# An attention and feed-forward kernel on eight cores: the projection in column groups, earlier folds of proj, and another order of copies

### What is the reference?

```python
Q = x @ WQ.T + bQ
K = tile((x @ WK.T + bK), 4)      # 512 columns, tiled to 2048
V = tile((x @ WV.T + bV), 4)
scores = where(causal, -inf, Q @ K.T)
attn = softmax(scores) / sqrt(128)
x = layernorm(x + (attn @ V) @ proj)
g = (x @ gate_w.T) * gate_s       # 2048 -> 5632
u = (x @ up_w.T) * up_s
out = (silu(g) * u) @ down_w.T * down_s
x = layernorm(x + out)
```

### Which lines change?

The projection of a tile is split into four calls of one column group each, with the bank as an argument; two stand between scores and values, two inside values (or before and inside a feed-forward unit). The exponential becomes a call of its own, and turn_x1 of the tile before is put ahead of it. The folds of proj begin in chunk 5, use three staging buffers until nine pieces are staged, and each piece goes to the buffer just folded. Transposes rotate over three banks. Query tile 5 is copied out of its chunk as tile 4 was, and q_tile and q_turn of tiles 4 and 5 move. Tiles 5 and 4 get y1 buffers of their own, and load_xq of the first two tiles stands before the last values of chunk 7. The gate of the load of chunk 1 is a later piece. Left out below are bookkeeping lines, and in norm_a the renaming of the index.

```diff
--- before.py
+++ after.py
@@ -127,12 +127,12 @@
     wv = sb("wv", [CT, DQ], BF16, 64)
     wqs = sb("wqs", [CT, DQ], BF16, 152)
     xown = sb("xown", [CT, 512], BF16, 16)
-    xown4 = sb("xown4", [CT, 128], BF16, 192)
+    xown4 = [sb("xown4", [CT, 128], BF16, 192), sb("xown5", [CT, 128], BF16, 196)]
     xch = [sb("xch0", [CT, 512], BF16, 32), sb("xch1", [CT, 512], BF16, 48)]
     stg = [sb("stg%d" % i, [4, 512], F32, 168 + 8 * i) for i in range(3)]
     pjs = sb("pjs", [4, D], BF16, 128)
     qT = sb("qT", [4, NQ], BF16, 144)
-    qn = [sb("qn0", [DQ], BF16, 205), sb("qn1", [DQ], BF16, 196)]
+    qn = sb("qn", [DQ], BF16, 205)
 
     LSC = [sb("lsc0", [4, 512], F32, 32), sb("lsc1", [3, 512], F32, 40)]
     LPP = [sb("lpp0", [4, 512], BF16, 184), sb("lpp1", [3, 512], BF16, 188)]
@@ -142,7 +142,7 @@
     UPP = sb("upp", [8, 512], BF16, 184)
     UZN = sb("uzn", [512], BF16, 78)
     x1b = sb("x1b", [D], BF16, 74)
-    y1 = [sb("y10", [D], F32, 168), sb("y11", [D], F32, 176)]
+    y1 = [sb("y1%d" % i, [D], F32, kb) for i, kb in enumerate((168, 176, 152, 160))]
     pt = [sb("pt%d" % i, [4, 128], BF16, 192 + i) for i in range(4)]
     zT = [sb("zT%d" % i, [4, 128], BF16, 196 + i) for i in range(4)]
 
@@ -212,7 +212,7 @@
         load_piece(wk, wkd, lo, hi, "wk%d" % p, t_wk)
         load_piece(xch[0], xT[0], lo, hi, "xa%d" % p, t_x[0])
         load_piece(wv, wvd, lo, hi, "wv%d" % p, t_wv)
-    load_x(1, [t_x[0][10]])
+    load_x(1, [t_x[0][12]])
 
 
...
@@ -245,38 +245,42 @@
                   [tl])
         t_stg[b] = table[i] = P.ve(
             lambda e: e.tensor_add(dst, stg[b][:, 0, :], stg[b][:, 1, :]), [t1])
+        return b
 
     n_wq = n_pj = 0
 
-    def stage_wq(gate=None):
+    def stage_wq(b, gate=None):
         nonlocal n_wq
         i = n_wq
         n_wq += 1
-        stage(wqd[i], t_wq, i, wqs[:, i, :], (i + 1) % 3, gate)
-
-    def stage_pj():
+        stage(wqd[i], t_wq, i, wqs[:, i, :], b, gate)
+
+    def stage_pj(b):
         nonlocal n_pj
         i = n_pj
         n_pj += 1
         g, c = i // 4, i % 4
-        stage(prd[g, c], t_pj, i, pjs[:, g, c * 512:(c + 1) * 512], i % 2)
+        stage(prd[g, c], t_pj, i, pjs[:, g, c * 512:(c + 1) * 512], b)
 
     def folds_wq(n):
         for _ in range(n):
-            fold()
+            b = fold()
             if n_wq < CT:
-                stage_wq()
+                stage_wq(b)
+            else:
+                stage_pj(b)
 
     def folds_pj(n):
         for _ in range(n):
-            fold()
-            if n_pj < 16:
-                stage_pj()
+            b = fold()
+
+            if n_pj < 16 and not (b == 2 and n_pj >= 9):
+                stage_pj(b)
 
 
     t_kT = [[None] * 4 for _ in range(NT)]
     t_vv = [None] * 32
-    t_own = [None] * 5
+    t_own = [None] * 6
     t_qT = [None] * NT
     t_kv = [None] * NT
 
...
@@ -351,34 +355,37 @@
             t_qT[i] = t_qT[0]
 
     t_qn = [None] * NT
+    t_qn_free = None
     t_bqb = None
 
     def q_tile(i, bk):
-        src = xown4[:] if i == 4 else xch[i % 2][:, :, 0:128]
+        src = xown4[i - 4][:] if i < 6 else xch[i % 2][:, :, 0:128]
         for ct in range(CT):
             tm = P.pe(lambda e, ct=ct: e.matmul(
                 bank[bk][:], src[:, ct, :], wqs[:, ct, :],
                 start=(ct == 0), stop=(ct == CT - 1)),
-                [bf[bk], t_wq[CT - 1], t_own[4]] if ct == 0 else (), ct == CT - 1)
-        if i > 4:
+                [bf[bk], t_wq[CT - 1], t_own[5]] if ct == 0 else (), ct == CT - 1)
+        if i > 5:
...
-        t_qn[i] = bf[bk] = P.ve(lambda e: e.tensor_add(qn[i % 2][:], bank[bk][:], bqb[:]),
-                                [tm, t_bqb, t_qT[i - 2]])
+        t_qn[i] = bf[bk] = P.ve(lambda e: e.tensor_add(qn[:], bank[bk][:], bqb[:]),
+                                [tm, t_bqb, t_qn_free])
 
     def q_turn(i, bk):
+        nonlocal t_qn_free
         for dq in range(4):
             tm = P.pe(lambda e, dq=dq: e.transpose(
-                bankb[bk][:, dq * 128:(dq + 1) * 128], qn[i % 2][:, dq * 128:(dq + 1) * 128],
+                bankb[bk][:, dq * 128:(dq + 1) * 128], qn[:, dq * 128:(dq + 1) * 128],
                 idb[:]), [bf[bk], t_qn[i], t_c["idb"]] if dq == 0 else (), dq == 3)
+        t_qn_free = tm
         t_qT[i] = bf[bk] = P.se(lambda e: e.activation(
             out=qT[:, :, i * 128:(i + 1) * 128],
             in_=bankb[bk][:, 0:512].rearrange("p (d t) -> p d t", d=4), func=AF.Copy), [tm])
 
     kv_first()
-    stage_wq(t_x[1][15])
-    stage_wq()
+    stage_wq(1, t_x[1][15])
+    stage_wq(2)
     for j in range(1, 7):
-        load_x(j + 1, [t_kv[j - 1], t_own[j - 1] if j - 1 <= 4 else None])
+        load_x(j + 1, [t_kv[j - 1], t_own[j - 1]])
         if j == 1:
             k_outer(j)
         else:
@@ -386,35 +393,36 @@
                 k_group(j, dq, dq)
                 if j == 6 and dq == 0:
                     q_turn(5, 6)
+                    q_tile(4, 4)
+                if j == 6 and dq == 1:
                     q_turn(4, 7)
+        if j == 6:
+            folds_pj(2)
         for sv in range(4):
             v_group(j, sv, 4 + sv)
-        if j <= 4:
+        if j <= 5:
             own_copy(j)
         if j == 1:
             t = P.ve(lambda e: e.tensor_add(stg[0][:, 0:2, :], stg[0][:, 0:2, :], stg[0][:, 2:4, :]),
                      [t_c["bqr"]])
             t_bqb = t_stg[0] = P.ve(
                 lambda e: e.tensor_add(bqb[:], stg[0][:, 0, :], stg[0][:, 1, :]), [t])
-            stage_wq()
+            stage_wq(0)
         if j < 5:
             folds_wq([0, 3, 4, 4, 5][j])
-        if j == 4:
-            stage_pj()
-            stage_pj()
         if j == 5:
+            folds_pj(3)
             q_batch()
-            q_tile(5, 4)
-            q_tile(4, 5)
-            folds_pj(4)
+            q_tile(5, 5)
+            folds_pj(3)
         if j == 6:
-            folds_pj(4)
+            folds_pj(2)
 
 
     order = [3, 2, 1, 0, 7, 6, 5, 4]
     place = {i: m for m, i in enumerate(order)}
-    S_BANKS, T_BANKS, Z_BANK, PJ_BANKS = [2, 3], [4, 5], 6, [7, 6]
-    ns = nt = npj = npt = 0
+    S_BANKS, T_BANKS, Z_BANK = [2, 3], [4, 5, 7], 6
+    ns = nt = npt = 0
...
@@ -439,10 +449,13 @@
     def pp_of(i):
         return (UPP, "u") if i > 3 else (LPP[(3 - i) % 2], (3 - i) % 2)
 
+    buf1 = [0, 1, 0, 1, 0, 1, 2, 3]
+
     def load_xq(m):
-        i = order[m]
-        t_xq[i] = P.dma("sync", lambda e: e.dma_start(out=y1[m % 2][:], in_=xq[i]), "xq%d" % (m % 2),
-                        [t_st1[order[m - 2]], t_x1b[order[m - 2]]] if m >= 2 else t_stg[0:2])
+        i, b = order[m], buf1[m]
+        w = [t_st1[order[m - 2]], t_x1b[order[m - 2]]] if 2 <= m < 6 else ([t_stg[b]] if m < 2 else [t_exp[4][-1]])
+        t_xq[i] = P.dma("sync", lambda e: e.dma_start(out=y1[b][:], in_=xq[i]), "xq%d" % b,
+                        [t for t in w if t is not None])
 
     def scores(i):
         nonlocal ns
@@ -464,8 +477,13 @@
                 op0=OP.mult, op1=OP.max, accum_out=mx[:, b, c:c + 1]), [tm, t_sc.get(key)])
         tn = P.ve(lambda e: e.tensor_reduce(
             nmx[:, i:i + 1], mx[:, b, 0:i + 1], axis=AX.X, op=OP.max, negate=True), [tv])
-
+        t_nm[i] = tn
+
+    def softmax(i):
+
+        buf, key = sc_of(i)
         pb, pkey = pp_of(i)
+        tn = t_nm[i]
         n = i + 1
         cuts = [(0, (n + 1) // 2, 0), ((n + 1) // 2, n, 1)] if n > 2 else [(0, n, 0)]
         te = []
...
-    def project(i):
-        nonlocal npj
-        b = place[i] % 2
+    def reciprocal(i):
         if i > 1:
             t1 = P.ve(lambda e: e.tensor_scalar(
                 out=rec[:, i:i + 1], in0=sm[:, i, 0:1], scalar1=sm[:, i, 1:2], scalar2=RSQ,
@@ -541,47 +557,53 @@
             t1 = P.ve(lambda e: e.tensor_scalar(
                 out=rec[:, i:i + 1], in0=sm[:, i, 0:1], scalar1=RSQ, scalar2=None,
                 op0=OP.mult), [t_exp[i][-1]])
-        t_rec = P.ve(lambda e: e.reciprocal(rec[:, i:i + 1], rec[:, i:i + 1]), [t1])
-        for c in range(4):
-            pb = PJ_BANKS[npj % 2]
-            npj += 1
-            for d in range(4):
-                tm = P.pe(lambda e, c=c, d=d, pb=pb: e.matmul(
-                    bank[pb][:], zT[i % 4][:, d, :], pjs[:, d, c * 512:(c + 1) * 512],
-                    start=(d == 0), stop=(d == 3)),
-                    [bf[pb], t_zTr[i], t_pj[15]] if d == 0 else (), d == 3)
-            ty = bf[pb] = P.ve(lambda e, c=c, pb=pb: e.scalar_tensor_tensor(
-                out=y1[b][:, c * 512:(c + 1) * 512], in0=bank[pb][:], scalar=rec[:, i:i + 1],
-                in1=y1[b][:, c * 512:(c + 1) * 512], op0=OP.mult, op1=OP.add),
-                [tm, t_rec, t_xq[i]])
-            ts = P.ve(lambda e, c=c: e.bn_stats(out=st[:, b, c, :], in_=y1[b][:, c * 512:(c + 1) * 512]),
-                      [ty])
+        t_rec[i] = P.ve(lambda e: e.reciprocal(rec[:, i:i + 1], rec[:, i:i + 1]), [t1])
+
+    def project(i, c, pb):
+
+        b, h = buf1[place[i]], place[i] % 2
```

(146 more changed lines are left out.)

### Where does the old version spend its time?

How to read it: one execution, slowest core, us unless ns; L and a number is a source line. 1 busy time by engine, 2 the same in 40 slices (tenths; PEclk the granted TensorE clock), 3 DMA queues, 4 the chain that set the end, 5 groups by cost and what they waited for, 6 DMA issues and landing times.

```text
span 1402.0 us, 14886 instructions; the slowest of 8 cores (1388.1 to 1402.0 us)
## 1 busy us (share of the span) xinstructions
PE 1304.4 (93%) x6120; PEld 588.7 (42%) x6120; DVE 331.7 (24%) x527; ACT 170.3 (12%) x251; POOL 78.9 (6%) x149
## 2 busy tenths in 40 slices
PE   5799999796777799999999999999999999999997
PEld 1344444342333344444444444444444444444433
DVE  0023422445454531111111111111111003040435
ACT  0110001122333430000110000000000000000000
POOL 4100000000000000000010000000000000000000
PEclk9899999998899999999999999999999999999999
DMA  9889976528321716434488443434330646465543
GB/s 134 137 195 234 241 184 153 207 90 179 113 99 61 197 44 120 90 63 92 86 136 145 80 79 73 85 66 90 61 60 0 137 78 138 79 119 104 94 154 151
DMA packets 35330, 162.93 MB, mean 116 GB/s; under 512 B 4160, under 2 KB 5056, under 8 KB 22208
## 3 DMA queue, kind: packets, MB, share of 16 engines
q0 software_dynamic: 20880, 92.28, 38.8%
q1 hardware_dynamic: 14384, 69.69, 14.4%
HBM read 237.46 MB, written 16.78 MB: 181 GB/s over the span
## 4 chain that ended last, share of the span: by engine, by line
PE 82%; DMA 9%; DVE 3%; issue 2%; ACT 1%; POOL 1%; DVEq 0%; ACTq 0%; SPq 0%; POOLq 0%
PE pb L621 42%; PE pb L773 21%; PE pb L298 6%; PE pb L293 6%; DMA wv<-wvd 3%; PE pb L508 2%; DMA xch<-xT 2%; DMA y<-xq 2%; PE pb L455 1%; DVE y L553 1%; PE pb L342 1%; DMA x1fd<-y 1%; DMA stg<-prd 1%; PE pb L359 1%; PE pb L487 1%
## 5 line engine op out<-in xcount | busy, mean ns | idle before, releaser
L621 PE MATMUL pb<-x1T,gu 128*128 128x512 bf16 x2816 | 609.6, 379 | 2.8 <-DVE x1T L597 2.8
L621 PEld LDWEIGHTS pb<-x1T,gu 128*128 128x128 bf16 x2816 | 275.7, 98 | 335.8 <-issue 5.2
L773 PE MATMUL pb<-dT,hT 128*128 128x512 bf16 x1408 | 306.1, 380 | 3.4 <-DMA dT<-dnd 3.0
L773 PEld LDWEIGHTS pb<-dT,hT 128*128 128x128 bf16 x1408 | 138.0, 98 | 171.3 <-issue 6.6
L639 DVE SCALAR_TENSOR_TENSOR hT<-pb,usc,sil 128x512 bf16<-128x512 f32 x88 | 66.0, 750 | 517.0 <-PE pb L621 517.0
L293 PE MATMUL pb<-xch,wk 128*128 128x512 bf16 x512 | 118.9, 387 | 15.4 <-DMA xch<-xT 14.9
L298 PE MATMUL pb<-wv,xch 128*128 128x512 bf16 x512 | 118.5, 388 | 9.1 <-DMA wv<-wvd 9.1
L633 ACT ACTIVATE sil<-pb,gsc 128x512 f32<-128x512 f32 x88 | 60.5, 687 | 512.9 <-PE pb L621 512.8
L293 PEld LDWEIGHTS pb<-xch,wk 128*128 128x128 bf16 x512 | 49.9, 99 | 80.1 <-issue 24.5
L298 PEld LDWEIGHTS pb<-wv,xch 128*128 128x128 bf16 x512 | 50.3, 99 | 73.7 <-issue 17.7
L794 DVE SCALAR_TENSOR_TENSOR y<-pb,dsb 128x512 f32<-128x512 f32 x32 | 22.1, 691 | 222.2 <-PE pb L773 222.0
(11 more groups left out here) (75 smaller groups left out, 423.3 us busy)
## 6 DMA issues: line engine op xcount, KB each, us to landing
gu<-gud POOLq DMA_DIRECT2D x46, 1024.0 KB, 8.6
dT<-dnd POOLq DMA_DIRECT2D x44, 512.0 KB, 5.1
stg<-wqd SPq DMA_DIRECT2D x16, 1024.0 KB, 18.7
stg<-prd SPq DMA_DIRECT2D x16, 1024.0 KB, 5.9
xch<-xT POOLq DMA_DIRECT2D x28, 512.0 KB, 16.9
y<-xq SPq DMA_DIRECT2D x8, 1024.0 KB, 6.0
x1fd<-y SPq DMA_DIRECT2D x8, 1024.0 KB, 4.5
x1r<-x1fd SPq DMA_DIRECT2D x4, 2048.0 KB, 16.3
```

The costliest lines, as they stand in the source:

```text
L621: tm = P.pe(lambda e, ct=ct: e.matmul(bank[bk][:], gu[s][:, w, ct, :], x1T[tch][:, ct, :], start=(ct == 0), stop=(ct == CT - 1)), [tg, bf[ ...
L773: return P.pe(lambda e: e.matmul(bank[tt][:], hT[tt // 4][:, it, (tt % 4) * 128:(tt % 4 + 1) * 128], dT[s % 8][:, it % 4, :], start=(it == ...
```

### How fast was the old version?

| what | value |
|---|---|
| time, median of 3 runs | 1400.73 us (1398.69 to 1402.69) |
| the profiled execution: its time, and the span of its slowest core (core 0) | 1403.57 us, 1402.0 us |
| spans of the 8 cores | 1388.1 to 1402.0 us |
| mean granted TensorE clock, over the cores | 0.975 to 0.983 |
| busy: PE, DVE, ACT | 1304.4 us (93%), 331.7 us (24%), 170.3 us (12%) |
| PE busy and granted clock, 245 to 280 us | 26.22 of 35 us, 0.90 |
| the same, 280 to 320 us | 36.39 of 40 us, 1.00 |
| the same, 320 to 350 us | 18.68 of 30 us, 0.83 |
| the same, 350 to 380 us | 21.93 of 30 us, 0.84 |
| the same, 380 to 420 us | 31.30 of 40 us, 0.95 |
| the same, 420 to 460 us | 27.47 of 40 us, 0.91 |
| the same, 460 to 500 us | 33.14 of 40 us, 0.92 |

### What happened to the run time?

New time over old: 0.9575, so faster.

The changed kernel takes 1342.06 us (median of 4 runs, 1339.91 to 1343.82) against 1401.71 us (1398.69 to 1404.19) of the kernel before in the same session: a ratio of 0.9575, 95% interval 0.955 to 0.9599, or 60 us less. In some executions the cores of one die run at a lower clock and take some per cent longer; all medians and ratios from here on leave these out. The forecast was 1364 us, 1349 to 1383 us: the right side, and well short of the size.

A forecast was written before the change was run, and what follows sets the result against it. TensorE, busy for 93% of the span, was taken to bound the kernel. Waits of 8 + 4 + 9 + 6 + 7 = 34 us plus some 3 us of clock gave 1400.7 - 37 = 1364 us, range 1349 to 1383 us.

The forecast's parts named there:

- the clock: Between 320 and 500 us the granted clock is 0.83 to 0.95; fewer gaps were to return some 3 us.
- the first feed-forward units: Projection waits there, mostly behind late loads of xq, about 12 us: two more buffers were to take away about 7 us.
- The second step that failed: In the attention and first feed-forward units, the forecast's remainders: 9 us back at x1's turn, 6 at scores and projection, 7 at late loads.
- four turns of x1: Transpose of z waits 14.5 us in four places for ScalarE's copy behind the exponential; 1.5 us stays each, about 9 go.
- waits of scores and projection: VectorE paces four projection groups in a row and scores wait 8.2 us; spreading them into values gives about 6 us.
- the load of xq: First projection waits 8.67 us for a load issued after the last fold; earlier folds and issue remove about 8 us.
- the transpose of q: It waits 6.6 us behind four folds of proj; about 4 us go, since two folds still stand ahead.
- The rival: Early folds block VectorE's queue, TensorE stalls over 40 us in chunks 6 and 7, about 1408 us; slower: chance 0.03.

### Why the prediction fell short

The main cause of the 60 us is the order of work around the attention: the projection in column groups between scores and values and inside values, and the turn of x1 ahead of the exponential, with the buffers that the tail needs. Put alone on the kernel before, this half (the order half) takes 43 us off; the earlier folds and loads alone (the supply half) take off 15 us. Within it the split projection weighs most: with the four groups in a row again in tiles 3 to 0 and all else changed, the kernel is 20.5 us slower; two instead of four y1 buffers cost 9.4 us, and the exponential ahead of the turn 4.3 us by the times, 7.7 us by the length of the attention. The third bank for transposes and the spread projections among the feed-forward units were not undone alone. Of the attention's 39.9 us, 29.0 us were idle time of TensorE and 10.9 us were the same matmuls at a higher clock.

**The step that failed most: the clock.** The forecast gave 34 us of waits and only some 3 us for the clock, a term for which it gave no working. Measured on the slowest cores, PE's busy time fell by 10.9 us in the attention and 2.5 us in the first feed-forward units, 13.4 us with the work unchanged. The profile of before showed a loss of this size. Its five stretches from 320 to 500 us have busy times of 18.68, 21.93, 31.30, 27.47 and 33.14 us at clocks of 0.83, 0.84, 0.95, 0.91 and 0.92; busy time times what is missing to 1 gives some 13.4 us. That it meets the measured 13.4 us is partly luck: the same product leaves 1.9 us in the changed kernel (77.50 us at 0.99 and 57.05 us at 0.98), so it names 11 to 12 us as recoverable.

Two of the stops quoted for their idle time showed it as well: after 8.67 us of idle time eight projection matmuls took 3.57 us where eight take 1.89 us, and after 2.02 us of idle time twenty score matmuls took 6.43 us where twenty take 5.03 us in the changed kernel, so that this stop cost 3.4 us. But not every stop costs so. Two more waits of scores in the kernel before, of 2.03 us each, are followed by scores at full speed, and slow matmuls stand behind each of the three long stops at the turn of x1. On its slowest core:

```profile
375.87 0.58 PE L526 MATMUL pb<-idb,uzn 128*128 128x128 bf16 x4 [5.00 <-ACT x1T L594]
378.10 1.91 PE L508 MATMUL pb<-vv,pt 128*128 128x512 bf16 x4
...
395.14 3.89 PE L455 MATMUL pb<-kT,qT 128*128 128x512 bf16 x16 [2.03 <-DVE usc__78 L462]
```

Four values matmuls take 1.91 us there and 1.03 us elsewhere; the sixteen of scores are no slower than in the changed kernel, where sixteen take 4.16 us.

The kernels line up along this. Attention stretch, slowest core of each:

| kernel | length, us | idle | busy | clock |
|---|---|---|---|---|
| before | 126.4 | 38.0 | 88.4 | 0.88 |
| before, supply half only | 117.6 | 29.5 | 88.1 | 0.90 |
| changed, projection in a row | 110.5 | 24.8 | 85.7 | 0.90 |
| before, order half only | 96.4 | 15.6 | 80.8 | 0.93 |
| changed, exponential first | 94.2 | 14.4 | 79.8 | 0.96 |
| changed | 86.5 | 9.0 | 77.5 | 0.99 |

The busy time falls with the idle time, though not in proportion: the supply half took 8.5 us of idle time, mostly the one long stop, and almost no busy time (0.2 us); the order half took 22.4 us of idle time and 7.5 us of busy time. So the clock came back with the stops that the order takes away, those at the turn and the scores; which of them carried how much was not separated.

**The second step that failed: what would be left of each wait was set too high.** The forecast let 1.5 us stay at each of four turns of x1 (the transpose of z waits there for ScalarE's copy) and gave 9 us; the stops fell from 14.5 to 3.8 us, 10.7 us. It let part of the waits of scores and projection come back inside values and gave 6 us; 8.2 + 2.7 us went and 1.3 us came back elsewhere, 9.6 us (what is left of the attention's 29.0 us beside the other two stops). It gave 7 us among the first feed-forward units; their idle time fell from 9.45 to 0.25 us. Together that is 7.5 us too little.

**Right in size, and in the main in mechanism: the load of xq and the transpose of q.** Forecast 8 and 4 us; the stop of 8.67 us went, and the 6.6 us behind the folds became 3.6 us. But what frees the first is not quite what the forecast named. With the folds at their old places and the load gated on its own staging buffer alone, the stop stays away; with the old gate on both buffers it is back, 2.6 to 7.2 us, even under the new order. So with late folds it is the looser gate that decides, and the forecast, which named only folds and place, overlooked it. It also took the load's 16.64 us as given. Before the change the load leaves 2 us behind four 1 MB loads of feed-forward weights; with late folds and the looser gate it leaves 3.5 us ahead of them and lands in 6.8 us, and in the changed kernel in 5.8 us. The gate thus moves the load one fold (5.5 us) and to the other side of these transfers, and the second is worth more than the first: about 10 us of its landing. These two kernels also differ in the copies of own columns and in chunk 1's gate, and earlier folds with the old gate were not run; whether those alone would have been enough stays open.

**Not in the sum: the start, and more of chunks 6 and 7.** Chunk 1's bulk, the first unbroken run of its matmuls, begins at 55.6 to 58.7 us on the eight cores of the changed kernel, with the later gate of its load; the five other kernels with that gate have medians of 57.5 to 59.1 us over their cores. With the old gate it begins at 56.5 to 62.1 us before the change (median 61.0 us) and at 58.1 to 64.5 us with the order half alone (median 62.1 us), and the metric is the slowest core. Each is one execution, and the gate was not tried alone, so that it is the cause is likely and not shown. By the batch of q the slowest core had gained 3.9 us. In chunks 6 and 7 the idle time fell by 6.0 us where 4 us were counted.

**The rival did not happen.** The forecast's way to a slower kernel was VectorE's queue, blocked by folds that wait for their loads. The changed kernel shows its trace: the transpose of q in chunk 6 waits 3.6 us behind such a fold. That is all that the waits show of it.

With the 13.4 us of clock from the profile in place of 3 the forecast would have stood at 1353 us. So the clock is the largest single miss, 10 us; the waits, whose return was set too low, and the start make up the rest.

### What carries over to other kernels?

Where an engine with a clock that falls with its activity stops many times, read two numbers for the stretch, its idle time and its busy time at the clock granted there, and count what both can give back: here a quarter of the attention's gain was in the busy time. In an in-order queue, look for the consumer that stands in a row (four groups, one VectorE) and for work of another tile that can stand between its pieces; here that was worth 20.5 us of 60. When a late load is the stop, look at its gate as well as at what it waits behind: here a gate on two buffers where one was needed held it for a whole fold, and let four large loads leave ahead of it.

### What did the runs show of the hardware?

The granted clock has two levels in these traces: a 128x512 matmul takes 0.43 us in a row at the lower (8 in 3.57 us, where the granted clock is 0.50 of full speed: 1.2 GHz) and 0.22 us at the upper (8 in 1.89 us, 2.4 GHz). "TensorE: Matmul & The Clock Gate" in the Trainium skill, in its section "What's actually happening", says that "the default state is throttled, and activity releases the throttle"; the traces agree: in the kernel before, the first four matmuls, after 7.19 us of nothing, take 1.87 us, and the fifth group of four takes 1.02 us. What I had not expected is how little idle time it took. In the changed kernel a stop of 1.70 us ahead of tile 7's values was followed by matmuls at full speed (four in 1.03 us); in the kernel before, after 2.02 us of idle time behind a stretch that was already broken up, twenty matmuls took 6.43 us; with the projection in a row, after 2.03 us, twenty took 5.02 us, and after the next stop of 2.03 us in the same kernel sixteen took 5.30 us. So stops of the same length cost differently, and the mean clock of the stretch, not a count of long stops, is what tells.

A load's time to land depended on what left ahead of it: the same 1 MB of xq took 5.8 us in the changed kernel, and 16.6 us before, behind four loads of 1 MB each.
